# State-space front: order of the gates, squares, step size and two rows of GpSimd work

## What was changed

The gate matmuls and Silus of pair 0 move from pair 0's block into pair 1's, behind pair 1's own gates, and GpSimd's gating waits for all four. Row 0's step-size product is issued ahead of its B/C product and waits for no gate; ScalarE copies B/C of row 0 behind Abs and Relu. The squares of norms 8 to 15 go from ScalarE to GpSimd, where those of 0 to 7 already are. GpSimd's four step-size products of rows 2 and 3 stand three units earlier in its order.

```diff
-    ON_POOL = 8
+    STEP_AT = [at - (3 if j in (2, 3) else 0) for j, at in enumerate(ROW_AT)]
...
                 def gate_product(pr):
                     for half in range(2):
-                        pe.wait_ge(u_done, 2 * pr + half + 1)
+                        if pr > 0:
+                            pe.wait_ge(u_done, 2 * pr + half + 1)
+                        else:
+                            pe.wait_ge(z_done, half + 1)
...
                 def project(j):
                     pr = j // 2
                     pe.wait_ge(u_done, j + 1)
-                    if j % 2 == 0:
+                    if j == 0:
+                        pe.wait_ge(u_done, 2)
+                        pe.matmul(aux[1][:, :CH], core.w_dtd, u[:, 0, :], start=True, stop=True).then_inc(dt_mm, 1)
+                    elif j % 2 == 0:
                         pe.wait_ge(z_done, 2 * pr + 1)
...
+                    if j == 0:
+                        return
...
-                        after_square(pe, n)
+                        pe.wait_ge(ln_squared, n + 1)
...
-                    if t - 5 in PAIR_AT:
+                    if t - 5 in PAIR_AT[1:]:
                         gate_product(PAIR_AT.index(t - 5))
+                    if t - 5 == PAIR_AT[1]:
+                        gate_product(0)
...
-                    for half in range(2):
-                        j = 2 * pr + half
-                        act.wait_ge(z_mm, j + 1)
+                    for j in {0: (), 1: (2, 3, 0, 1)}.get(pr, (2 * pr, 2 * pr + 1)):
+                        act.wait_ge(z_mm, (2, 3, 0, 1)[j] + 1 if j < 4 else j + 1)
                         after(act, gated, j + 1 - ZB)
-                        act.activation(z[:, j % ZB, :], aux[half][:, :CH], ACT.Silu, bias=p["b_z"]).then_inc(z_done, 1)
+                        act.activation(z[:, j % ZB, :], aux[j % 2][:, :CH], ACT.Silu, bias=p["b_z"]).then_inc(z_done, 1)
...
-                def project(j):
+                def states_row(j):
...
+                def project(j):
+                    if j > 0:
+                        states_row(j)
                     act.wait_ge(dt_mm, j + 1)
...
+                    if j == 0:
+                        states_row(j)
...
                 def norm(step):
-                    n = step
-                    if ON_POOL <= n < NP:
-                        act.wait_ge(ln_centred, n + 1)
-                        after(act, ln_var, n - 3)
-                        act.activation(sq[:, n % 4, :], xc[:, n % 4, :], ACT.Square).then_inc(ln_squared[1], 1)
...
                 def gate(k):
                     pool.wait_ge(y_out, k + 1)
+                    pool.wait_ge(z_done, max(k + 1, 4))
...
-                    if t in LN_AT and LN_AT[t] < ON_POOL:
+                    if t in LN_AT and LN_AT[t] < NP:
                         square(LN_AT[t])
...
-                    if t - NU - 7 in ROW_AT:
-                        high_part(ROW_AT.index(t - NU - 7))
+                    if t - NU - 7 in STEP_AT:
+                        high_part(STEP_AT.index(t - NU - 7))
...
-                    if t - NU - 11 in ROW_AT:
-                        step_input(ROW_AT.index(t - NU - 11))
+                    if t - NU - 11 in STEP_AT:
+                        step_input(STEP_AT.index(t - NU - 11))
```

More of the change, by code:

```diff
@@ L1131, in mamba @@
     ln_mean, ln_centred, ln_squared, ln_var, ln_logged, ln_rstd, ln_scaled = (
-        s("mb_ln_mean"), s("mb_ln_centred"), (s("mb_ln_squared0"), s("mb_ln_squared1")), s("mb_ln_var"), s("mb_ln_logged"), s("mb_ln_rstd"),
+        s("mb_ln_mean"), s("mb_ln_centred"), s("mb_ln_squared"), s("mb_ln_var"), s("mb_ln_logged"), s("mb_ln_rstd"),
         s("mb_ln_scaled"))
@@ L1153, in after @@
             eng.wait_ge(signal, n)
[L1155 to L1160, removed]
     with ExitStack() as ctx:
@@ L1450, in norm @@
                         after(dve, ln_scaled, n - 3)
-                        after_square(dve, n - 4)
+                        after(dve, ln_squared, n - 3)
                         dve.tensor_tensor(xc[:, n % 4, :], x[:, pair_cols(n)], dr[n % 2][:, :CH],
@@ L1473, in stage @@
                     pool.wait_ge(ln_scaled, pr + 1)
-                    after(pool, z_mm, 2 * (pr - 1))
+                    after(pool, z_mm, 4 if pr == 2 else 2 * (pr - 1))
                     if pr < 2:
@@ L1520, in square @@
                     after(pool, ln_var, n - 3)
-                    pool.tensor_tensor(sq[:, n % 4, :], xc[:, n % 4, :], xc[:, n % 4, :], ALU.mult).then_inc(ln_squared[0], 1)
+                    pool.tensor_tensor(sq[:, n % 4, :], xc[:, n % 4, :], xc[:, n % 4, :], ALU.mult).then_inc(ln_squared, 1)
                 for t in range(-4 * NU, ALL + NU):
                     k, w = t // NU, t % NU
-                    if t in LN_AT and LN_AT[t] < ON_POOL:
+                    if t in LN_AT and LN_AT[t] < NP:
                         square(LN_AT[t])
@@ L1528, in _ @@
                         output(t - 1)
-                    if t - NU - 7 in ROW_AT:
-                        high_part(ROW_AT.index(t - NU - 7))
[L1531 to L1534, removed]
-                    if t - NU - 11 in ROW_AT:
-                        step_input(ROW_AT.index(t - NU - 11))
+                    if t - NU - 7 in STEP_AT:
+                        high_part(STEP_AT.index(t - NU - 7))
+                    if t - NU - 8 in STEP_AT:
+                        low_part(STEP_AT.index(t - NU - 8))
+                    if t - NU - 9 in STEP_AT:
+                        step_size(STEP_AT.index(t - NU - 9))
+                    if t - NU - 11 in STEP_AT:
+                        step_input(STEP_AT.index(t - NU - 11))
                     if w == 5 and 0 <= k - 1 < NK:
```

## The program it belongs to

```python
h = h + attn_ref(layernorm(h), ...)      # 4 sequences, L = 3168, 64 channels; DI = 128, NS = 16
# in _mamba(x):
xz = x @ in_proj_w.T + in_proj_b
xi, z = split(xz, 2)
xi = silu(causal_conv(xi))               # called u in the kernel
dt, Bs, Cs = split(xi @ x_proj_w.T, [16, 32])
dt = softplus(dt @ dt_proj_w.T + dt_proj_b)
dA, dBu = exp(dt * A), dt * Bs * xi
h_t = dA_t * h_(t-1) + dBu_t             # scan along L
y = (sum over states of C_t * h_t + xi * D) * silu(z)
return y @ out_proj_w.T + out_proj_b
```

## Baseline

| what | value |
| --- | --- |
| median of 3 runs | 1938.59 us (1936.9 to 1938.91) |
| profiled execution, its time / its span | 1939.4 us / 1937.6 us |
| state-space stage: first norm / first driving product / last scan starts | 760.6 / 803.68 / 1524.5 us |
| scans, VectorE | 64 without carry, 968 ns median; 448 with carry, 1048 ns median |
| 760.0 to 777.5 us: VectorE, ScalarE, GpSimd busy | 4.00, 11.29, 5.21 of 17.50 us |
| 777.5 to 797.0 us: the same | 12.32, 17.17, 8.71 of 19.50 us |
| 797.0 to 803.7 us: the same | 3.30, 6.44, 2.42 of 6.70 us |
| 803.7 to 846.0 us: the same | 42.29, 28.92, 37.92 of 42.30 us |
| 846.0 to 896.0 us: the same | 45.01, 37.83, 46.43 of 50.00 us |

### One profiled run, no edit

How to read it: one execution, slowest core, us unless ns; L and a number is a source line. 1 busy time by engine, 2 the same in 40 slices (tenths; PEclk the granted TensorE clock), 3 DMA queues, 4 the chain that set the end, 5 groups by cost and what they waited for, 6 DMA issues and landing times. The chain is left out here.

```text
span 1937.6 us, 44402 instructions
## 1 busy us (share of the span) xinstructions
PE 1608.7 (83%) x15576; PEld 636.2 (33%) x15576; DVE 1362.0 (70%) x1949; ACT 1349.0 (70%) x2676; POOL 1313.8 (68%) x1474
## 2 busy tenths in 40 slices
PE   7699997969999889868777767777677687699999
PEld 3365653225656523312222222222221122233332
DVE  5588885138888632799999999999999625522221
ACT  6588887667888776866776677776665477455555
POOL 4766673056877431599999999999999614455553
PEclk9799998999999899876766776766765699899999
DMA  2000000000000000556665555666555000355553
GB/s 80 4 6 9 6 6 2 1 4 3 9 9 6 3 1 1 119 120 138 134 134 129 119 119 129 135 134 133 124 119 119 22 1 1 69 111 115 120 120 81
DMA packets 61901, 130.45 MB, mean 67 GB/s; under 512 B 19264, under 2 KB 38528, under 8 KB 59392
## 3 DMA queue, kind: packets, MB, share of 16 engines
q1 hardware_dynamic: 61696, 127.73, 29.3%
HBM read 110.27 MB, written 17.44 MB: 66 GB/s over the span
## 5 line engine op out<-in xcount | busy, mean ns | idle before, releaser
L1487 POOL TENSOR_TENSOR mb_hc<-mb_hst,mb_crep 128x396 f32<-128x396 f32 x512 | 516.5, 1028 | 39.5 <-DVE mb_hst L1443 34.9
L1443 DVE TENSOR_TENSOR_SCAN mb_hst<-mb_da,mb_carry,mb_dr 128x396 f32<-128x396 f32 x448 | 470.7, 1051 | 0.0
L1307 ACT ACTIVATE mb_da<-mb_rep,a_t 128x396 f32<-128x396 f32 x512 | 304.4, 618 | 151.6 <-DVE mb_hst L1443 144.5
L1429 DVE TENSOR_TENSOR mb_dr<-mb_rep,mb_brep 128x396 f32<-128x396 f32 x512 | 292.9, 572 | 5.0 <-issue 5.0
L1257 PE MATMUL mb_ysum<-mb_hc,pack_mamba 128*32 128x396 f32 x1024 | 164.7, 728 | 107.4 <-POOL mb_hc L1487 107.2
L499 POOL TENSOR_TENSOR at_km<-at_kf,pack_base 128x784 f32<-128x784 f32 x128 | 192.2, 1515 | 51.4 <-ACT at_kf L744 51.4
L1687 ACT ACTIVATE me_hid<-me_ps,pack_moe 128x396 f32<-128x396 f32 x256 | 137.4, 588 | 124.4 <-PE me_ps L1624 124.4
L1675 POOL TENSOR_TENSOR me_xm<-y,me_spread 128x396 f32<-128x396 f32 x128 | 130.5, 1026 | 129.2 <-PE me_ps L1624 78.2
L1245 PE MATMUL mb_brep<-mb_bc,pack_mamba 32*128 32x396 f32 x256 | 159.8, 713 | 28.9 <-DVE mb_dr L1429 28.3
L240 POOL TENSOR_TENSOR cn_sq<-cn_xs 128x396 f32<-128x396 f32 x82 | 69.7, 852 | 166.4 <-DVE cn_xs L212 166.0
L771 ACT ACTIVATE at_pt<-at_tp 98x512 f32<-98x512 f32 x256 | 137.8, 590 | 26.7 <-PE at_tp L610 26.5
(11 more groups left out here) (218 smaller groups left out, 3243.9 us busy)
## 6 DMA issues: line engine op xcount, KB each, us to landing
mb_rep<-dt_rows SPq DMA_DIRECT2D x128, 396.0 KB, 6.4
mb_crep<-c_rows SPq DMA_DIRECT2D x128, 198.0 KB, 8.4
me_spread<-c_rows SPq DMA_DIRECT2D x32, 792.0 KB, 8.1
dt_rows<-mb_dtu SPq DMA_DIRECT2D x32, 396.0 KB, 2.4
out_dram<-me_tok SPq DMA_DIRECT2D x32, 99.0 KB
tx_w<-txt_w_dram SPq DMA_DIRECT2D x12, 129.0 KB, 2.1
pack_swin<-swin_dram SPq DMA_DIRECT2D x2, 649.5 KB, 5.5
pack_mamba<-mamba_dram SPq DMA_DIRECT2D x1, 1040.5 KB, 8.3
```

The source lines that it names most:

```text
L1307: act.activation(da[:, g % DAB, :], rep[:, k % 2, w % 4, 0, :], ACT.Exp, scale=p["A"][:, w:w + 1]).then_inc(decay, 1)
L1429: dve.tensor_tensor(dr[g % DRB][:, :CH], rep[:, k % 2, w % 4, 1, :], brep[g4 % 2][:, :CH], ALU.mult).then_inc(driven, 1)
L1443: dve.tensor_tensor_scan(hst[:, g % HSB, :], da[:, g % DAB, :], dr[g % DRB][:, :CH], before, ALU.mult, ALU.add).then_inc(scanned, 1)
L1487: pool.tensor_tensor(hc[:, g % HCB, :], hst[:, g % HSB, :], crep[:, k % 2, w // 4, :], ALU.mult).then_inc(hc_done, 1)
```

## Forecast, written ahead of the run

VectorE was taken to run almost without a gap from its first driving product to the stage's end, so a later start lengthens the kernel. Sum: 1938.6 + 2.8 (start) + 0.2 (behind it) = 1941.6 us, range 1937.0 to 1945.0.

## Measured

New time over old: 1.0028, so close to no change.

| kernel | median us (lowest to highest, runs) | ratio to the kernel before, 95% interval |
| --- | --- | --- |
| before | 1937.55 (1933.43 to 1939.17, 20) | |
| changed | 1941.93 (1938.01 to 1949.05, 20) | 1.0028 (1.0021 to 1.0036) |

The ratio is 5.4 us (0.0028 x 1937.55; the interval is 4.1 to 7.0 us); the medians differ by 4.4 us. The profiled execution of the changed kernel has a span of 1940.4 us.

The account below looks back on a forecast made before the run.

Parts of the forecast that it names:

- Squares on GpSimd, row 0 behind them: Before VectorE's first driving product: row 0's step input ends some 6 us later on GpSimd, of which 3 us show.
- some 3 us of slack: Before the first driving product: row 0's replicating load had landed some 3 us before VectorE was free of the norms.
- The gates out of the first chain: Stage opening: the first pair's gates leave the chain between u and the first Abs; everything behind is 1.5 us earlier.
- The squares' own slowing: Up to norm 13's centring: GpSimd squares of 1.10 us, with row 0's other three products between them, cost 1.8 us.
- The second pair's block: Behind VectorE's start: the moved gates hold ScalarE about 2.4 us, delaying row 2's logarithm; near zero, 0.2 us lost.
- the 4.19 us wait at unit 36: VectorE's later stall in the state-space stage: it hangs on row 2's arrival and stays at 4.19 us.
- The term of 0.2 us for all behind the start: After the first driving product: row 2's later logarithm against GpSimd's three-unit gain, near zero, taken as 0.2 us lost.
- GpSimd's lead of rows 2 and 3: Behind VectorE's start: the three units' gain is offset by row 2's later logarithm; near zero, 0.2 us lost.

## Looking back

### Why the prediction held, and where it missed

**What decided the outcome.** Moving the squares of norms 8 to 15 to GpSimd made the kernel slower. They stand between row 0's four step-size products in GpSimd's order, so row 0's step input ended 34.2 us after the stage's first table load instead of 28.3, its replicated load landed after VectorE was through with the norms, and VectorE waited 2.97 us for it, where it had not waited before. With that one move made in the kernel before, it was 4.3 us slower (1.9 to 6.6) and the same wait was 3.00 us. With that one part taken out of the change, the kernel was 1.9 us faster than before (0.2 to 3.7). The full change was 5.4 us slower by its ratio (4.1 to 7.0), 4.4 us by the medians.

**Squares on GpSimd, row 0 behind them: the right path, its cost too small.** The prediction had the step input 6 us late and, after some 3 us of slack, VectorE's start 2.8 us late. In the first profile the step input was 5.9 us late and the first driving product 3.2. But the front of the kernel before had run there with TensorE at a granted clock of 0.59 between 14 and 18 us, and that of the changed kernel at 1.00. A second profile of the changed kernel had 0.62 there: against it the step input was 6.7 us late and the first product 4.1. So at like clock 1.3 us of the loss at the start were missing from the sum: the step input came 0.7 us later than forecast, and the slack was some 2.6 us. The slack is the time in which the load used to lie ready while VectorE was still at the norms.

**The gates out of the first chain: about right, for one level of the clock.** The prediction took 1.5 us for everything behind them. From the table load ahead of the first Silus to the centring of norm 5 it was 9.1 us before, and 7.7 to 7.9 us in three kernels with the gates moved whose clock in that stretch was as low: 1.1 to 1.4 us. Where the clock was 1.00, it was 7.4 us with the gates at home and 6.8 with them moved: 0.6 us. The squares' own slowing was put at 1.8 us: from norm 5 to norm 13 it took 13.3 us before and 14.6 and 15.3 us in the two profiles of the changed kernel, so 1.3 and 2.0 us.

**The second pair's block: a step that missed.** The prediction saw only ScalarE held by the two moved gates, and a late row 2. It did not see TensorE: the four gate products share two PSUM banks, the selection of B for units 12 to 15 (the thirteenth driving product and the three behind it) stands behind them, and VectorE waited 2.15 us (2.35 in a second profile) at unit 12, where it had not waited. With the gates back this wait was 0.62 us. The prediction also said that the 4.19 us wait at unit 36 hangs on row 2's arrival and stays. Its chain does start there, but VectorE does not wait for row 2's data, which it has used since unit 32, the row's first: it waits for the selection of B, which stands behind the third pair's gates and projections on TensorE. From row 2's arrival at ScalarE to unit 36 it took 8.5 us with the granted clock at 1.00 in the 8.3 us ahead of that unit, 10.1 us in four kernels at 0.79 (the kernel before among them) and 11.2 us in two at 0.57 to 0.59. So this wait was 1.43 us in one profile of the changed kernel and 3.71 in the other. The term of 0.2 us for all behind the start is too small for the second profile: the last scan was 3.1 and 6.6 us late in two profiles whose first scans were 3.2 and 4.1 us late. VectorE's waits of this kind sum to 5.0 us before, and to 4.8 and 7.4 us in the two profiles, which accounts for it.

**GpSimd's lead of rows 2 and 3: near zero, as far as it shows.** With the lead taken back the ratio was 1.0030, against 1.0028. In the trace the lead brings row 2's step input 1.3 us forward. It could bring no more, as GpSimd stood idle 2.36 us before row 2's first product, waiting for ScalarE's logarithm, which the moved gates had made late. Counted from the first driving product, the step input still came 1.0 us later than before. What the lead is worth in the kernel's time is not resolved by these runs.

**The sum.** 1941.6 us was forecast and 1941.93 measured, and so close a hit is luck: against the kernel before of the same runs the loss is 4.4 to 5.4 us and not 3.0, and the median of 20 runs of the kernel before is 1.0 us lower than that of the three that the forecast started from, so the two errors took each other away in part. The direction and the main cause held; the loss was under-sized by a third or more, with about 1.3 us missing at VectorE's start and the rest behind it. The prediction gave its highest chance, 0.52, to a change within 0.2%; the measured one is 0.28% slower (0.21 to 0.36), to which it gave 0.35.

### What to carry to other kernels

An engine's order is a queue: before giving an engine more to do, look which item at the end of that stretch releases a transfer, and how long its result lies unused; that slack (some 3 us here) is all that can be spent. If swapping the order only moves the lateness from one chain to the other, as when all of row 0's products were put ahead of the squares (the kernel stayed 4.1 us slower than before), look whether the engine is then idle. Here GpSimd was, for 7.1 us, so its total load does not explain the loss in that order. In both orders tried, the squares were better left on ScalarE. Work moved out of a front lands on every engine that it uses: two gates moved on ScalarE were also four matmul instructions in front of another consumer on TensorE. And before two profiles are compared to a microsecond, compare the granted clock of the stretch; here it hid about 1 us of the loss.

### What the runs showed of the hardware

A square of 128x396 in float32 takes 0.53 us on ScalarE (the median of eight in the kernel before) and 1.10 to 1.17 us on GpSimd when VectorE is active beside it; a two-input product takes 1.02 us on GpSimd, and the driving product 0.57 us on VectorE. The Trainium skill, "GPSIMD Engine Reference", section 4.1 Engine selection, says that two-input elementwise work on GpSimd runs about half as fast as on VectorE and belongs on VectorE. By that the trace agrees (1.02 against 0.57 us).

VectorE's normalizing product with both inputs in SBUF (line 1460) takes 0.56 us alone, and 1.35 to 1.40 us where a GpSimd operation with two SBUF inputs had begun just before it. Timeline of the changed kernel:

```profile
786.07 1.04 POOL L1495 TENSOR_TENSOR mb_ee<-mb_e,mb_ee 128x396 f32<-128x396 f32 x1
786.16 1.37 DVE L1460 TENSOR_TENSOR y<-mb_hst 128x396 f32<-128x396 f32 x1
...
790.42 0.56 DVE L1460 TENSOR_TENSOR y<-mb_hst 128x396 f32<-128x396 f32 x1
```

The Trainium skill, "GPSIMD Engine Reference", section 8 Key points, says that GpSimd shares its SBUF interfaces with VectorE and contends with its instructions that read two inputs from SBUF. The lines agree: the slow product ends at 787.53 us, 0.42 us after the GpSimd operation (787.11).

TensorE's granted clock is at one of two levels, 1.2 and 2.4 GHz (a value between 0.50 and 1.00 is the mean of a stretch that has both), and where it falls differs from one execution to the next of the same kernel: 1.00 in one profile and 0.59 in the other in the stretch before unit 36 (the 37th driving product). The same 22 matmuls took 4.67 and 7.41 us there, and the wait was 1.43 and 3.71 us. The Trainium skill, "TensorE: Matmul & The Clock Gate", Part 1, says that the gate's observation runs free of the kernel's start, so that one kernel meets it in another phase each time; the two profiles agree. A single profile is thus good for waits that repeat and poor for sums of a few microseconds in a stage with a half-idle TensorE.
